# A graph network step on one core: direct groups moved to the end of the table, bank pairs marked singly, more embedding slots

**Profiler page.** The page is one execution under the profiler, slowest core; times in us unless marked ns, Lnnn a source line. Parts: engine busy times, 40 slices in busy tenths (PEclk is TensorE's granted clock), DMA queues, the critical chain, the costliest instruction groups (busy, mean ns, idle before and its releaser), DMA issues.

```text
span 1416.0 us, 29688 instructions
## 1 busy us (share of the span) xinstructions
PE 1395.9 (99%) x8968; PEld 1392.1 (98%) x8968; DVE 1121.5 (79%) x2014; ACT 1008.6 (71%) x2157; POOL 845.5 (60%) x863
## 2 busy tenths in 40 slices
PE   8998999999999999999999999999999999999998
PEld 8998999999999999999999999999999999999998
DVE  7995877877877877877877877877877877877877
ACT  3333777777777777777777777777777777777776
POOL 4002776666666666666666666666666666666660
PEclk9999999999999999999999999999999999999999
DMA  9998999999999999999999999999999999999993
GB/s 336 413 407 324 349 372 346 334 340 338 332 338 335 337 328 333 336 333 337 338 337 339 331 338 326 337 339 329 337 337 334 336 329 332 342 332 330 339 341 108
DMA packets 166951, 473.62 MB, mean 334 GB/s; under 512 B 31232, under 2 KB 81984, under 8 KB 166912
## 3 DMA queue, kind: packets, MB, share of 16 engines
q0 software_dynamic: 65296, 320.31, 65.9%
q1 hardware_dynamic: 93856, 113.04, 24.7%
q10 hardware_dynamic: 7760, 39.78, 6.9%
HBM read 380.73 MB, written 92.27 MB: 334 GB/s over the span
## 4 chain that ended last, share of the span: by engine, by line
PE 96%; DMA 2%; DVE 1%; issue 0%; SPq 0%; ACT 0%; ACTq 0%; POOL 0%; DVEq 0%; POOLq 0%
PE gate_ps L405 60%; PE agg_ps L388 29%; PE gate_ps L339 5%; DMA emb_rows<-emb 1%; PE agg_ps L326 1%; DMA table<-rows 1%; DMA bias_tab<-b_tab 0%; DMA rows<-table,near_index 0%; DVE rows L549 0%; DVE diff L616 0%; DVE result L622 0%; SPq L220 0%; DVE clamped L581 0%; SPq L214 0%; DVE new L597 0%
## 5 line engine op out<-in xcount | busy, mean ns | idle before, releaser
L297 POOL DMA_INDIRECT rows<-table,near_index x812 | 823.6, 1014 | 501.0 <-issue 215.6
L405 PE MATMUL gate_ps<-w_high,x_high 128*125 128x384 f32 x1640 | 594.1, 362 | 1.1 <-ACT gate_ps L480 1.1
L405 PE MATMUL gate_ps<-w_high,x_low 128*125 128x384 f32 x1640 | 555.1, 338 | 0.0
L405 PE MATMUL gate_ps<-w_low,x_high 128*125 128x384 f32 x1640 | 551.5, 336 | 0.0
L388 PE MATMUL agg_ps<-adj,rows 125*128 125x150 f32 x3280 | 486.7, 291 | 5.3 <-DMA rows<-table,near_index 5.3
L388 PEld LDWEIGHTS agg_ps<-adj,rows 125*128 125x128 f32 x3280 | 464.4, 189 | 5.7 <-DMA rows<-table,near_index 5.6
L472 ACT ACTIVATE x_high<-agg_ps 128x500 fp32r<-128x500 f32 x410 | 243.9, 595 | 171.7 <-PE agg_ps L388 169.2
L490 ACT ACTIVATE rz<-gate_ps 125x512 f32<-125x512 f32 x410 | 244.7, 597 | 146.0 <-PE gate_ps L405 144.8
L597 DVE TENSOR_TENSOR new<-rz,rows 125x256 f32<-125x256 f32 x410 | 174.9, 427 | 193.0 <-ACT rz L490 183.0
L589 DVE TENSOR_TENSOR x_low<-agg_ps,x_high 128x500 fp32r<-128x500 f32 x410 | 279.1, 681 | 52.4 <-ACT x_high L472 11.9
L405 PEld LDWEIGHTS gate_ps<-w_high,x_high 128*125 128x125 f32 x1640 | 305.3, 186 | 1.4 <-DVE x_low L589 1.4
(11 more groups left out here) (41 smaller groups left out, 441.1 us busy)
## 6 DMA issues: line engine op xcount, KB each, us to landing
out<-result SPq DMA_DIRECT2D x205, 256.0 KB
adj<-adjacency SPq DMA_DIRECT2D x548, 75.0 KB
table<-rows ACTq DMA_DIRECT2D x49, 768.0 KB, 7.5
rows<-table,near_index POOLq DMA_INDIRECT x812, 6.5
adj<-adjacency SPq DMA_DIRECT2D x274, 37.5 KB
emb_rows<-emb SPq DMA_DIRECT2D x49, 128.0 KB, 7.4
item<-items POOLq DMA_DIRECT2D x1, 432.0 KB, 6.1
w_all<-w_ih ACTq DMA_DIRECT2D x1, 384.0 KB, 4.6
```

The costliest lines, as they stand in the source:

```text
L297: pool.indirect_dma_start(out=rows[:, slot, q, :], out_offset=None, in_=table, in_offset=bass.IndirectOffsetOnAxis(ap=near_index[:, part, ...
L405: last = nc.tensor.matmul(pair[0:HALF, q * BANK:q * BANK + GATES * HIDDEN], x[:, x_slot, 2 * n + q, 0:HALF], w[:, n, :], start=False, stop ...
```

**Starting point.**

| what | value |
|---|---|
| median of 3 runs | 1417.27 us (1417.23 to 1419.87) |
| profiled execution, and its span | 1417.8 us, 1416.0 us |
| TensorE busy | 1395.9 us (99%) |
| VectorE, ScalarE, GpSimd busy | 79%, 71%, 60% |
| last store of the table: issued, landed | 120.20 us, 127.95 us |
| aggregation of group 4 (the first from the table) begins | 135.25 us |
| sums of group 4's gates end, groups 5 and 6 already aggregated | 146.31 us |
| DMA from 120 to 125 us: share, rate | 0.88, 365 GB/s |
| VectorE busy from 30 to 40 us | 9.88 of 10 us |
| granted TensorE clock from 135 to 145 us, and from 145 to 160 us | 0.84, 1.00 |

**Computes.**

```python
hidden = emb[items]                                              # 2048 x 50 x 128
input_in  = A[:, :, :n] @ (hidden @ w_in.T + b_in) + b_iah       # n = 50
input_out = A[:, :, n:] @ (hidden @ w_out.T + b_out) + b_oah
gi = concatenate([input_in, input_out], axis=2) @ w_ih.T + b_ih  # 384 columns
gh = hidden @ w_hh.T + b_hh
i_r, i_i, i_n = split(gi, 3); h_r, h_i, h_n = split(gh, 3)
resetgate, inputgate = sigmoid(i_r + h_r), sigmoid(i_i + h_i)
newgate = tanh(i_n + resetgate * h_n)
return newgate + inputgate * (hidden - newgate)
```

**Change tried.** The number of direct groups goes from four to five, and their entries stand behind the 49 table tiles (entries 49 to 53) in place of between them. The second half of the last entry's products is interleaved with the aggregations of groups 0 and 1, and every bank pair is marked as soon as its last row has been read. Embedding blocks have 16 slots for 8, the table's staging 7 for 8 (five direct slots and seven staging slots share the twelve row slots). The table's bias is stored in DRAM as 128 equal rows and loaded from SyncE's queue as the third transfer; `spread` goes to ScalarE's queue.

```diff
-TABLE_SLOTS = 8
+EMB_SLOTS = 16
+STAGE_SLOTS = 7
-DIRECT, DIRECT_AT, DIRECT_STEP = 4, 13, 7
+DIRECT = 5
 ENTRIES = TABLE_TILES + DIRECT
...
 def direct_at(i):
-    g = directs_before(i)
-    return g if g < DIRECT and i == DIRECT_AT + g * DIRECT_STEP else None
+    return i - TABLE_TILES if i >= TABLE_TILES else None
...
             def load_emb(t):
-                s, r = t % TABLE_SLOTS, t // TABLE_SLOTS
+                s, r = t % EMB_SLOTS, t // EMB_SLOTS
                 if r > 0:
-                    sp.wait_ge(state_copied, t - TABLE_SLOTS + 1)
-                    sp.wait_ge(emb_transposed, entry_of(t - TABLE_SLOTS) + 1)
+                    sp.wait_ge(state_copied, t - EMB_SLOTS + 1)
+                    sp.wait_ge(emb_transposed, t - EMB_SLOTS + 1)
...
-            sp.dma_start(spread[:, :, :], b_agg).then_inc(spread_loaded, 16)
+            sp.dma_start(bias_tab[:, :], b_tab).then_inc(biases_loaded, 16)
...
-            def mark_banks():
-                pe.wait_ge(row_ready, 2 * ENTRIES)
-                pe.wait_ge(w_high_ready, 2)
-                pe.wait_ge(w_low_ready, 2)
-                for pair in gate_ps:
-                    for q in range(2):
-                        last = nc.tensor.matmul(pair[:, q * BANK:q * BANK + GATES * HIDDEN], w_high[:, 0, 0:128],
-                                                w_high[:, 0, :], start=True, stop=True)
-                last.then_inc(banks_marked, 1)
+            def mark_pair(p):
+                pe.wait_ge(row_ready, 2 * ENTRIES - PAIRS + p + 1)
+                if p == 0:
+                    pe.wait_ge(w_high_ready, 2)
+                    pe.wait_ge(w_low_ready, 2)
+                for q in range(2):
+                    last = nc.tensor.matmul(gate_ps[p][:, q * BANK:q * BANK + GATES * HIDDEN], w_high[:, 0, 0:128],
+                                            w_high[:, 0, :], start=True, stop=True)
+                last.then_inc(pairs_marked, 1)
...
-            pe.wait_ge(row_ready, 2 * (DIRECT_AT + (DIRECT - 1) * DIRECT_STEP + 1))
             aggregate(0, 0)
+            linear(ENTRIES - 1, 0)
+            mark_pair(0)
+            linear(ENTRIES - 1, 1)
             aggregate(0, 1)
-            mark_banks()
+            mark_pair(1)
 
             def step(r, s):
                 ahead = later(r, s, 2)
-                if is_first(r) and s == 0:
-                    gates(r, s)
-                    aggregate(*ahead)
+                if is_first(r) and s < DIRECT:
+                    if s == 0:
+                        gates(r, s)
+                        aggregate(*ahead)
+                        mark_pair(2)
+                    elif s < DIRECT - 2:
+                        aggregate(*ahead)
+                        gates(r, s)
+                    else:
+                        gates(r, s)
+                        if s == DIRECT - 1:
+                            aggregate(r, DIRECT)
+                            aggregate(r, DIRECT + 1)
                     return
...
+            act.dma_start(spread[:, :, :], b_agg).then_inc(spread_loaded, 16)
             act.dma_start(bias_ih[:, :], b_ih.partition_broadcast(128)).then_inc(biases_loaded, 16)
-            act.dma_start(bias_tab[:, :], b_tab.partition_broadcast(128)).then_inc(biases_loaded, 16)
...
             def store_rows(t):
-                s = t % TABLE_SLOTS
-                act.wait_ge(row_ready, 2 * (entry_of(t) + 1))
+                s = t % STAGE_SLOTS
+                act.wait_ge(row_ready, 2 * (t + 1))
                 act.wait_ge(state_copied, t + 1)
                 act.dma_start(table_v[t], rows[:, DIRECT + s, :, :]).then_inc(row_stored[s], 16)
...
+                    if i >= STAGE_SLOTS:
+                        act.wait_ge(row_stored[i % STAGE_SLOTS], 16 * (i // STAGE_SLOTS))
+                    nc.scalar.activation(rows[:, DIRECT + i % STAGE_SLOTS, :, H_AT:ROW],
+                                         emb_rows[:, i % EMB_SLOTS, :, :], ACT.Copy).then_inc(state_copied, 1)
+                if 2 <= i < TABLE_TILES + 2:
+                    store_rows(i - 2)
...
-        "b_tab": np.concatenate([np.asarray(L0_rec_b_in), np.asarray(L0_rec_b_out), np.asarray(L0_rec_b_hh)]),
+        "b_tab": np.tile(np.concatenate([np.asarray(L0_rec_b_in), np.asarray(L0_rec_b_out),
+                                         np.asarray(L0_rec_b_hh)]), (128, 1)),
```

More of the change, by code:

```diff
@@ L43 @@
 assert BODY % ROW_SLOTS == 0 and BODY % (X_SLOTS * AGG_BANKS) == 0 and BODY % (TRIO * ADJ_SLOTS) == 0
-assert DIRECT + TABLE_SLOTS <= ROW_SLOTS
+assert DIRECT + STAGE_SLOTS <= ROW_SLOTS and ENTRIES % (2 * PAIRS) == 0
 assert BODY % TAIL_SLOTS == 0 and GROUPS % 2 == 0 and LAST % 2 == 0 and ROW_SLOTS % 2 == 0
@@ L69, in later @@
     return r + (s + n) // BODY, (s + n) % BODY
-def directs_before(i):
-    return min(DIRECT, max(0, -(-(i - DIRECT_AT) // DIRECT_STEP)))
 def direct_at(i):
-    g = directs_before(i)
-    return g if g < DIRECT and i == DIRECT_AT + g * DIRECT_STEP else None
[L81 to L86, removed]
+    return i - TABLE_TILES if i >= TABLE_TILES else None
 def exists(r, s):
@@ L130, in build @@
         ident = sbuf("ident", [128, 128])
-        emb_rows = sbuf("emb_rows", [128, TABLE_SLOTS, 2, HIDDEN])
+        emb_rows = sbuf("emb_rows", [128, EMB_SLOTS, 2, HIDDEN])
         emb_high = sbuf("emb_high", [HIDDEN, 2, TABLE_TILE], f32r)
@@ L158, in build @@
         w_low_ready = sem("w_low_ready")
-        banks_marked = sem("banks_marked")
+        pairs_marked = sem("pairs_marked")
         zeroed = sem("zeroed")
-        emb_loaded = [sem(f"emb_loaded{s}") for s in range(TABLE_SLOTS)]
+        emb_loaded = [sem(f"emb_loaded{s}") for s in range(EMB_SLOTS)]
         ident_loaded = sem("ident_loaded")
@@ L170, in build @@
         row_ready = sem("row_ready")
-        row_stored = [sem(f"row_stored{s}") for s in range(TABLE_SLOTS)]
+        row_stored = [sem(f"row_stored{s}") for s in range(STAGE_SLOTS)]
         lane_ready = sem("lane_ready")
@@ L279, in _ @@
                     ).then_inc(rows_loaded[g], 16)
-            for s in range(TABLE_SLOTS):
-                pool.wait_ge(row_stored[s], 16 * len(range(s, TABLE_TILES, TABLE_SLOTS)))
+            for s in range(STAGE_SLOTS):
+                pool.wait_ge(row_stored[s], 16 * len(range(s, TABLE_TILES, STAGE_SLOTS)))
             def step(r, s):
@@ L315, in transpose_emb @@
             def transpose_emb(i):
-                g, t = direct_at(i), tile_at(i)
+                g = direct_at(i)
                 if g is None:
-                    pe.wait_ge(emb_loaded[t % TABLE_SLOTS], 16 * (t // TABLE_SLOTS + 1))
+                    pe.wait_ge(emb_loaded[i % EMB_SLOTS], 16 * (i // EMB_SLOTS + 1))
                 else:
@@ L324, in transpose_emb @@
                 for n in range(2):
-                    source = emb_rows[:, t % TABLE_SLOTS, n, :] if g is None else rows[:, g, n, H_AT:ROW]
+                    source = emb_rows[:, i % EMB_SLOTS, n, :] if g is None else rows[:, g, n, H_AT:ROW]
                     last = nc.tensor.transpose(agg_ps[:, at + n * 128:at + (n + 1) * 128], source, ident[:, :])
@@ L357, in _ @@
             linear(0, 1)
-            for i in range(1, ENTRIES):
-                if i + 1 < ENTRIES:
-                    transpose_emb(i + 1)
+            for i in range(1, ENTRIES - 1):
+                transpose_emb(i + 1)
                 for n in range(2):
                     linear(i, n)
-            def mark_banks():
-                pe.wait_ge(row_ready, 2 * ENTRIES)
-                pe.wait_ge(w_high_ready, 2)
-                pe.wait_ge(w_low_ready, 2)
-                for pair in gate_ps:
-                    for q in range(2):
-                        last = nc.tensor.matmul(pair[:, q * BANK:q * BANK + GATES * HIDDEN], w_high[:, 0, 0:128],
-                                                w_high[:, 0, :], start=True, stop=True)
-                last.then_inc(banks_marked, 1)
+            def mark_pair(p):
[7 more added lines that the diff above has]
+                last.then_inc(pairs_marked, 1)
             def aggregate(r, s):
@@ L378, in aggregate @@
                 slot, adj_slot, c = s % ROW_SLOTS, (s // TRIO) % ADJ_SLOTS, s % TRIO
+                if is_first(r) and s < DIRECT:
+                    pe.wait_ge(row_ready, 2 * (TABLE_TILES + s + 1))
                 pe.wait_ge(rows_loaded[slot], 32 * (r * (BODY // ROW_SLOTS) + s // ROW_SLOTS + 1))
@@ L453, in _ @@
                 if direct_at(i) is None:
[L454 to L467, removed]
+                    if i >= STAGE_SLOTS:
[4 more added lines that the diff above has]
+                    store_rows(i - 2)
+                if i == SPLIT_AT:
+                    act.wait_ge(gate_weights_loaded, 16)
+                    for n in range(2):
+                        nc.scalar.activation(w_high[:, n, :], w_all[:, n, :], ACT.Copy).then_inc(w_high_ready, 1)
             def x_high_part(r, s):
@@ L477, in seed @@
                 pair = gate_ps[s % PAIRS]
```

(15 more changed lines are left out.)

**Forecast.** TensorE, busy 99%, was taken to set the time. From rows at 116 us, 9.9 us direct entries, 7.1 aggregations, 10.5 gates, about 1.3 marks and 0.5 waits end near 145 us, against 146.3; forecast 1415.5 us, range 1411.5 to 1418.5.

**Outcome.** Run time went up by 0.74%.

The changed kernel takes 1428.89 us (median of 13 runs, 1421.53 to 1438.45) against 1419.06 us (13 runs, 1417.23 to 1420.74) for the kernel before on the same chips: a ratio of 1.0074 with a 95% interval of 1.0060 to 1.0088, so it is 0.7% slower. Its runs also spread over 17 us where those of before spread over 3.5 us. The profiled execution was the slowest of them, 1438.45 us with a span of 1436.5 us; before it was 1417.8 us and 1416.0 us.

What follows compares the result with a forecast made beforehand.

Steps and rivals of the forecast that it cites:

- only the first 146 us could change: Whole kernel: TensorE is busy 99% of the span and the loop over groups is untouched, so gains come only before it.
- TensorE's wait of 5.3 us for the first gather from the table: Behind the last tile: five direct entries (9.9 us) and about 19 us of aggregations and gates should make it vanish.
- the slow clock behind it: Behind the wait for the first gather: the clock of 0.84 should vanish along with that wait.
- the DMA would pace the table's tiles: Table phase: tiles at 1.98 us ask for 463 GB/s of a full DMA; staging fills, VectorE and TensorE wait for stores.
- a forecast of 116 us for its rows: End of the table tiles: last tile's rows ready at 116 us, its store landing at about 124 us after 8 us.
- The last store: End of the table phase: expected to land at about 124 us in place of 127.95, with 8 us under way.
- The sum over TensorE's work: After 116 us: direct entries 9.9, seven aggregations 7.1, five gates 10.5, marks about 1.3, waits some 0.5; ends about 145 us.
- marks and waits: In TensorE's sum behind the last tile: about 1.3 us for the marks and some 0.5 us of waits.
- its own sum: Start of the kernel, up to the last of these aggregations and gates: ends at about 145 us, against 146.3 us.
- a worse pace of the tiles: Table phase: last rows ready only at 120 us, the sum ends at 149.3 us, the kernel takes about 1420 us.

**Why the prediction was wrong.**

**The loop was taken for untouched.** Behind the table, every engine runs a rolled loop over the groups; SyncE's part of it issues the transfers that bring the adjacency to TensorE, three groups at a time. The prediction said that this loop is the same, so that only the first 146 us could change, and summed those. This is the step that failed. The loop's text is the same, but not its place in SyncE's program. Sixteen embedding slots need eight instructions fewer ahead of the loop, and these eight pushed the loop's start over a border of the 8 KB blocks in which its code is loaded. The loop now reaches into one block more, and at each of its nine turns SyncE waits 3.9 to 5.2 us for code behind its branch and 1.0 to 2.1 us again a few instructions on. Between 360 and 1360 us the trace has 44 packets of its code in the changed kernel and none in the one before. The adjacency that it issues there comes late: TensorE waited for it nine times, 15.1 us in the profiled execution. Eight idle instructions put back ahead of the loop brought the changed kernel from 1428.89 to 1416.02 us. Eight instructions taken out of the kernel before, with nothing else of the change, brought it from 1419.08 to 1434.57 us. That is the main cause of the measured outcome, shown from both sides. That it is the loop's place and not the number of instructions was tried too: 60 more in the changed kernel gave 1415.54 us and no pause, and 96 more brought the pause behind the branch back, with 1417.48 us (one run each).

**TensorE's clock takes a further part.** In three of the nine turns the wait was followed by a granted clock at the lower of its two levels, 1.2 in place of 2.4 GHz. Windows of the changed kernel around one of them:

```profile
492.00:494.00 2.00, 0.58 (x3) 0.58 (x4) 0.75 (x2) 0.00 (x0) 1.67 (x2) 0.91 1.01 370
494.00:496.00 2.00, 2.00 (x9) 2.00 (x8) 0.00 (x0) 0.34 (x1) 1.42 (x2) 0.50 1.04 279
```

The aggregation and the gates behind that wait took 2.19 and 2.81 us; 1.02 and 2.10 us are usual. The loss can be added up from the turns, against those of the changed kernel with eight instructions put back. TensorE starts 16.5 us later in all on the data that it waits for, which is the 15.1 us of waits and the lost overlap of the first matmul with the one before it. The six turns at the full clock lose 0.1 us more each. The three with the slow clock lose 1.5 to 1.7 us more each, so that the clock costs about 4.7 us. With that the nine turns are 22.1 us longer (1034.0 against 1011.9 us), of the 23.4 us lost behind 143.4 us in that execution. The other 1.3 us were lost ahead of the first turn, where the kernel with eight instructions put back loses 1.6 us, so they don't come from the pauses; they weren't traced to one place.

The Trainium skill, "TensorE: Matmul & The Clock Gate", section "Part 1: The HAM clock gate", says that an idle array falls back to half its clock; the 0.50 behind this wait agrees. Not every wait brought it on: the longest of the nine, of 2.6 us, didn't, and one of 2.0 us did.

**The spread.** The length of the pauses differs from turn to turn, and the data land close to the moment when TensorE wants them. I read the spread of 17 us as coming from that, which isn't shown: there is one profile of each kernel. The changed kernel with eight instructions put back, and so without a pause, spread over 1.9 us in ten runs, and the kernel before over 3.5 us.

**What was right about the start of the kernel.** The prediction held that TensorE's wait of 5.3 us for the first gather from the table would vanish, with the slow clock behind it; it did, in every form of the changed kernel. It held that the DMA would pace the table's tiles once the direct groups no longer stand between them, so that most of the room won is given back. That is in the trace too: ScalarE waited 33 times, 42.2 us, for a store before it could reuse one of the seven staging slots, and a store took 10.9 us to land where 7.5 us were usual before. The last tile's store was issued at 116.2 us, against a forecast of 116 us for its rows.

**What was off in size there.** The last store was expected to be under way for 8 us and to land at 124 us in place of 127.95 us. It was under way for 10.7 us and landed at 126.87 us. The gathers from the table, which wait for it, began at 127.77 us against 128.76 us, so this moved by about 1 us and not by 4. It cost nothing, because TensorE had the direct groups until 141 us. The sum over TensorE's work erred the other way. It let the direct entries begin at 116 us, when the last tile's rows are ready, but TensorE was through with that tile at 114.9 us (115.4 us with eight instructions put back); the three marks took 1.05 us, and 1.8 us had been put down for marks and waits. The end of this stretch was forecast for about 145 us and measured at 143.9 us in the kernel with eight instructions put back (146.3 us before).

**Luck in the nearness.** That kernel's 1416.02 us lies 0.5 us from the 1415.5 us forecast, but not for the forecast's reasons alone. The forecast was a gain of 1.8 us on the 1417.27 us that three runs of the kernel before had given; its own sum (145 against 146.3 us) gives 1.3 us. Measured was a gain of 3.06 us (0.22%) on the 1419.08 us of thirteen runs. In the profiled execution, 1.6 us of the lead of 2.4 us at 143.9 us were lost again before the loop's first turn at 362.4 us, in part in two waits of 0.5 and 0.7 us. The work that was costed came out in the right direction, with 1.3 us more of a gain than forecast; what was missing from the sum was the code's own transfers.

**The way in which it was said it could go wrong.** The forecast named a worse pace of the tiles, with group 4's gates summed and groups 5 and 6 aggregated only at 149.3 us, and about 1420 us for the kernel. That didn't happen: the same point was reached at 143.4 us in the changed kernel, slow as it is.

**What to carry to other kernels.**

A rolled loop has a place in its engine's program, and any edit ahead of it moves it, even one that only drops waits. Where a rolled loop is in the kernel, count each engine's instructions ahead of it and in it, look at the pause behind each branch in the trace and at the instruction packets while the loop runs: here none while it turned went with no pause, and about five a turn with the pauses. An engine with little work of its own can take such a pause only if what it issues next isn't wanted soon. So either issue earlier, or shift the loop's start until it reaches into as few blocks as it can; here eight idle instructions did it. Issuing earlier was not tried.

**What the runs showed of the hardware that was not expected.**

- SyncE's code came in packets of 8 KB, on queue 14. Queue 8 had packets of 16 KB (21 packets, 0.34 MB); whose code it carries no run here shows. The Trainium skill, "Runtime: NRT & Kernel Launch", section "Instruction fetch mechanics", has blocks of 16 KiB with 256 instructions, and a buffer that is filled ahead purely in sequence. Here the measurement decides on the size: 8 KB, and about 126 instructions from packet to packet.
- A loop of 302 instructions that began on a border, or by the count 52 instructions into a block, ran nine turns without a packet, so it was kept whole. One that began 8 instructions ahead of a border or 88 into a block was loaded anew in part at every turn (44 packets between 360 and 1360 us). By 128 instructions to 8 KB the first two reach into three blocks and the last two into four. That the borders lie there is worked out from the place of the second pause. How many blocks the engine can hold, and which it drops, wasn't tried.
- One pause behind the branch lasts 3.6 to 5.4 us, though a packet of 8 KB mostly takes only 0.3 us on its engine (0.9 us at most there). The packet starts 2.0 to 3.8 us after the branch, and SyncE goes on 1.0 to 1.4 us after its end. The DMA's share was 0.83 from 477.0 to 481.4 us, during the pause of 4.46 us; whether an idle DMA would shorten the pause was not tried.
